# Maxima fills in pairs of the two row halves, and the scores' diagonal mask by constant rows and a select on GpSimd

### What does this kernel compute?

```python
xn = _layernorm(x)
qkv = xn @ w_attn + b_attn
scores = jnp.einsum('bqhd,bkhd->bhqk', q, k) * SCALE
rel = pos[None, :] - pos[:, None]
scores = jnp.where(rel <= 0, scores + slopes[:, None, None] * rel, -jnp.inf)
attn = jax.nn.softmax(scores, axis=-1)
s = jnp.einsum('bhqk,bkhd->bqhd', attn, v).reshape(B, S, HIDDEN) @ w_proj + b_proj
g = _silu(xn @ kernel + bias + lora_delta)
out = x + s * g
```

### Which lines change?

Each maxima fill is issued together with the same fill of the other row half (`max_pair`), matmul by matmul in turn, into two PSUM banks. Units take two and four fills in turn in place of three, and the place of the pair among the unit's other work depends on the unit's parity; VectorE's loop follows the same counts. In the FFN stage a pair follows every second k.

The scores' mask matmuls are gone. Seven constant rows in each half of q's and k's operands (`stairs`, written once by GpSimd and copied by DMA) make the product large and negative where a query's block of 16 lies before the key's block of 16 in the diagonal block; the diagonal 128 columns are a matmul with these rows, the other columns one without them. What is left in the 16 x 16 blocks on the diagonal is set to zero by a select on GpSimd in the probabilities (128 x 4 x 128), after ScalarE's exponentials and before PV. GpSimd's split of the projected q and k, which stood at the start of its step, now comes after units 3 and 7.

```diff
@@ -33,6 +33,10 @@
 NEGMAX0 = PROD + PIECES
 ROWS_MAX = NEGMAX0
 ROWS_ALL = NEGMAX0 + 2
+STAIR = 16
+STAIRS = P // STAIR - 1
+ROWS_DIAGONAL = ROWS_ALL + STAIRS
+STAIR_TOP = 2.0 ** 15
 Q_PIECES = [0, 0, 1]
 K_PIECES = [0, 1, 0]
 STACKED = 16 * 2 * (2 * len(Q_PIECES) + 1)
@@ -101,6 +105,7 @@
 
 FILL = {0: ("qk", 0), 2: ("qk", 1), 4: ("qk", 2), 6: ("qk", 3), 7: ("neg",), 8: ("v", 0), 10: ("v", 1)}
 WEIGHTS_AT = 2
+SPLIT_AT = (3, 7)
 EMPTY = {n + 1: what for n, what in FILL.items()}
 
 
@@ -115,12 +120,17 @@
     return kb >= CT * c
 
 
+def count_of(n):
+
+    return 2 * PER_UNIT // 3 * (1 + n % 2)
+
+
 def maxes_of(n, near, far):
 
-
+    at = sum(map(count_of, range(n % HALF_U)))
     if n < HALF_U:
-        return [(1, HALF_M + PER_UNIT * n + i) for i in range(PER_UNIT)] if near else []
-    return [(2, PER_UNIT * (n - HALF_U) + i) for i in range(PER_UNIT)] if far else []
+        return [(1, HALF_M + at + i) for i in range(0, count_of(n), 2)] if near else []
+    return [(2, at + i) for i in range(0, count_of(n), 2)] if far else []
 
 
 def rows_of(half, n):
@@ -484,6 +498,13 @@
                 sp.dma_start(t[RANK:RC, :, :], repeated(lbsT, 1, 4)).then_inc(s_bcat, 16)
             sp.wait_ge(s_ones, 2 * STEPS)
             stack(0, 1)
+            sp.wait_ge(s_stairs, 5)
+            for t in qks:
+                for half in range(2):
+                    to = half * HALF + ROWS_ALL
+                    for a in range(2):
+                        sp.dma_start(t[to:to + STAIRS, a, :, :].rearrange("p h (b n) -> p (h b) n", n=P),
+                                     repeated(stairs[:, a, :], 1, PAIRS * QT)).then_inc(s_stairst, 16)
             stack(0, 2)
             neg_rows(0, 0)
             vs.add(2)
@@ -703,30 +725,37 @@
                 if t == of - 1:
                     m.then_inc(s_misc, 1)
 
-            def max_part(trip, ahead, i):
+            def max_pair(trip, ahead, i):
 
                 u = ahead % STEPS
                 h, f = MAXES[i]
-                half, pair = h % 2, h // 2
+                pair = h // 2
                 if i == 0:
                     stacked.add(STACKED)
                     pe.wait_ge(s_stack, stacked.n)
-                to, at = next_bank(max_banks, s_mx_free, maxed), 0
+                to = [next_bank(max_banks, s_mx_free, maxed) for half in range(2)]
                 runs, _ = FILLS[f]
+                at = 0
                 for t, first, segments in runs:
                     w = segments * P
                     own = first + segments - 1 == t
-                    m = pe.matmul(to[:, at:at + w], q_of(u, half, ROWS_MAX, pair, t * P, (t + 1) * P),
-                                  k_of(u, half, ROWS_MAX, pair, first * P, first * P + w), start=True,
-                                  stop=not own)
+                    last = at + w == CH
+                    for half in range(2):
+                        m = pe.matmul(to[half][:, at:at + w], q_of(u, half, ROWS_MAX, pair, t * P, (t + 1) * P),
+                                      k_of(u, half, ROWS_MAX, pair, first * P, first * P + w), start=True,
+                                      stop=not own)
+                        if last and not own:
+                            m.then_inc(s_mx, 1)
                     at += w
                     if own:
-                        rows = rows_of(half, HALF)
                         for e in range(2):
                             lo = at - P + e * HALF
-                            m = pe.matmul(to[:, lo:lo + HALF], maskb[rows, e, :], identb[rows, e, e * HALF:(e + 1) * HALF],
-                                          start=False, stop=(e == 1))
-                m.then_inc(s_mx, 1)
+                            for half in range(2):
+                                rows = rows_of(half, HALF)
+                                m = pe.matmul(to[half][:, lo:lo + HALF], maskb[rows, e, :],
+                                              identb[rows, e, e * HALF:(e + 1) * HALF], start=False, stop=(e == 1))
+                                if last and e == 1:
+                                    m.then_inc(s_mx, 1)
 
             def neg_part(trip):
 
@@ -740,27 +769,21 @@
 
             def score_part(trip, u, n, pair):
 
-                first = 1 - MAXES[maxed.n % NM - 1][0] % 2
-                halves = (first, 1 - first)
-
                 c, kb = UNITS[n]
                 w = width(n)
+                if pairs.n == 0:
+                    pe.wait_ge(s_stairst, 16 * STEPS * 2 * 2)
                 if n == 0 and pair == 0:
 
                     negrows.add(NEGROWS)
                     pe.wait_ge(s_negrows, negrows.n)
 
                 pe.wait_ge(s_exp, pairs.n + 1)
-                for j in halves:
-                    m = pe.matmul(stp[pairs.n % 2][:, j, 0:w], k_of(u, j, ROWS_ALL, pair, kb * P, (kb + 1) * P),
-                                  q_of(u, j, ROWS_ALL, pair, (c + 1) * CH - w, (c + 1) * CH), start=True,
-                                  stop=not diagonal(n))
-                if diagonal(n):
-                    for e in range(2):
-                        for j in halves:
-                            rows = rows_of(j, HALF)
-                            m = pe.matmul(stp[pairs.n % 2][:, j, 0:P], identb[rows, e, :], maskb[rows, e, :],
-                                          start=False, stop=(e == 1))
+                lo, own = (c + 1) * CH - w, P if diagonal(n) else 0
+                for rows, x0, x1 in (ROWS_DIAGONAL, 0, own), (ROWS_ALL, own, w):
+                    for j in range(2) if x0 < x1 else ():
+                        m = pe.matmul(stp[pairs.n % 2][:, j, x0:x1], k_of(u, j, rows, pair, kb * P, (kb + 1) * P),
+                                      q_of(u, j, rows, pair, lo + x0, lo + x1), start=True, stop=True)
                 m.then_inc(s_scores, 1)
                 pairs.add()
 
@@ -770,7 +793,10 @@
                 w = width(n)
                 g, b = u % 2, u // 2
                 exps.add(2)
-                pe.wait_ge(s_exp, exps.n + 2)
+                if diagonal(n):
+                    pe.wait_ge(s_causal, causal.add())
+                else:
+                    pe.wait_ge(s_exp, exps.n + 2)
                 if kb == 0:
                     chunks.add()
                     pe.wait_ge(s_acc_free, chunks.n)
@@ -839,8 +865,9 @@
                     else:
                         m = pe.matmul(ring[i % 4], axT[0:RC, i * P:(i + 1) * P], bcat[g // 4][:, g % 4, :],
                                       start=False, stop=True)
-                    if todo and k < PER_FFN:
-                        max_part(0, *todo.pop(0))
+                    if todo and k < PER_FFN and k % 2:
+                        max_pair(0, *todo.pop(0))
+                        todo.pop(0)
                 m.then_inc(s_ff, 1)
                 if i in QK_AT:
                     qk_all(2, QK_AT.index(i))
@@ -872,13 +899,14 @@
                             score_part(trip, u, n + 1, pair)
                         elif plan.neg:
                             score_part(trip, (u + 1) % STEPS, 0, pair)
-                        if todo:
-                            max_part(trip, u + todo[0][0], todo.pop(0)[1])
+                        if todo and pair == 1 - n % 2:
+                            ahead, i = todo.pop(0)
+                            max_pair(trip, u + ahead, i)
                     fill(trip, u, n, plan, 0)
-                    if todo:
-                        max_part(trip, u + todo[0][0], todo.pop(0)[1])
                     fill(trip, u, n, plan, 1)
                     pv_part(trip, u, n)
+                    for ahead, i in todo:
+                        max_pair(trip, u + ahead, i)
                     fill(trip, u, n, plan, 2)
                     if last and u == 2 and n == HALF_U:
                         at_all.append(next_bank(scale_banks, s_wpp, Tally()))
@@ -1333,13 +1361,13 @@
                     if n == CT:
                         acc_out(trip, 0)
                     todo = maxes_of(n, plan.near, plan.far)
-                    for j in range(PER_UNIT):
+                    for j in range(count_of(n)):
 
                         if plan.neg and n == HALF_U:
                             for link in (0, 1) if j == 0 else (2,) if j == 1 else ():
                                 neg_part(trip, link)
                         if todo:
-                            max_part(trip, todo[j][1])
+                            max_part(trip, todo[j // 2][1] + j % 2)
                     if last and u == 1 and n == HALF_U:
                         inverse(0)
                     if last and u == 2 and n == HALF_U:
@@ -1420,16 +1448,26 @@
             hi = Tally()
             mids = Tally()
 
-            def split(trip, fills):
-
-                for c in range(CHUNKS):
-                    part = slice(c * CH, (c + 1) * CH)
-                    hi.add(fills)
-                    pool.wait_ge(s_hi, hi.n)
```

(65 more changed lines are left out.)

### Where does the old version spend its time?

How to read it: one execution, slowest core, us unless ns; L and a number is a source line. 1 busy time by engine, 2 the same in 40 slices (tenths; PEclk the granted TensorE clock), 3 DMA queues, 4 the chain that set the end, 5 groups by cost and what they waited for, 6 DMA issues and landing times.

```text
span 809.1 us, 17284 instructions
## 1 busy us (share of the span) xinstructions
PE 724.0 (89%) x7385; PEld 363.2 (45%) x7385; DVE 545.5 (67%) x919; ACT 432.3 (53%) x582; POOL 118.8 (15%) x112
## 2 busy tenths in 40 slices
PE   2589999989999999999999999999999999885597
PEld 1265633334545454545545454545545454421143
DVE  6975355635676766766676766667676678874788
ACT  4570211126676756767665666666665667676000
POOL 3645000001010201101010102101000100012400
PEclk9799999998999999999999999999999999898599
DMA  9920311310101010111101010101101021317095
GB/s 279 267 93 16 93 53 39 107 66 8 43 29 63 8 50 19 51 36 43 43 28 49 9 62 12 59 31 47 41 17 46 11 84 37 99 53 188 13 326 219
DMA packets 48180, 57.41 MB, mean 71 GB/s; under 512 B 17504, under 2 KB 24360, under 8 KB 48104
## 3 DMA queue, kind: packets, MB, share of 16 engines
q1 hardware_dynamic: 45800, 52.12, 20.8%
q10 hardware_dynamic: 2304, 4.20, 1.4%
HBM read 29.09 MB, written 9.11 MB: 47 GB/s over the span
## 4 chain that ended last, share of the span: by engine, by line
PE 69%; ACT 12%; DVE 7%; SPq 5%; DMA 3%; issue 2%; POOL 0%; POOLq 0%; ACTq 0%; DVEq 0%
PE accp L778 15%; PE fillp L719 11%; PE fillp L684 11%; ACT probs L1056 10%; PE stp L755 8%; PE stp L837 6%; PE fillp L699 6%; PE stp L762 3%; PE fillp L727 3%; DMA sc<-inv_d 2%; PE stp L907 2%; PE stp L840 2%; PE stp L817 1%; SPq L399 1%; DVE tops L1264 1%
## 5 line engine op out<-in xcount | busy, mean ns | idle before, releaser
L1264 DVE TENSOR_REDUCE tops<-fillp 128x4 f32<-128x512 f32 x576 | 373.9, 686 | 207.3 <-PE fillp L727 109.9
L1056 ACT ACTIVATE probs<-stp,exp_scale 128x1024 f32<-128x1024 f32 (+3 forms) x384 | 325.7, 896 | 31.8 <-PE stp L762 19.7
L719 PE MATMUL fillp<-qks 51*128 51x512 f16 (+3 forms) x832 | 201.1, 315 | 0.0
L778 PE MATMUL accp<-probs,va 128*32 128x512 f32 (+3 forms) x1536 | 165.4, 503 | 2.3 <-DVE raw L1300 2.3
L755 PE MATMUL stp<-qks 53*128 53x512 f16 (+3 forms) x768 | 138.8, 335 | 28.8 <-ACT probs L1056 27.9
L755 PEld LDWEIGHTS stp<-qks 53*128 53x128 f16 x768 | 40.7, 93 | 170.3 <-ACT probs L1056 107.0
L684 PE MATMUL fillp<-xs,wqks 128*128 128x256 f16 (+1 forms) x696 | 106.1, 291 | 5.3 <-POOL wqks L1448 5.3
L727 PE MATMUL fillp<-identb,maskb 64*128 64x64 bf16 x1024 | 97.8, 189 | 0.0
L960 ACT ACTIVATE qk<-fillp,bqk,qk_back 128x256 f32<-128x256 f32 (+1 forms) x58 | 33.9, 585 | 106.4 <-PE fillp L684 102.4
L719 PEld LDWEIGHTS fillp<-qks 51*128 51x128 f16 x832 | 70.5, 93 | 38.4 <-issue 22.4
L727 PEld LDWEIGHTS fillp<-identb,maskb 64*128 64x128 bf16 x1024 | 79.2, 96 | 17.8 <-issue 0.9
(11 more groups left out here) (140 smaller groups left out, 508.8 us busy)
## 6 DMA issues: line engine op xcount, KB each, us to landing
qks<-pieces SPq DMA_DIRECT2D x192, 64.0 KB
probs<-in_L_attn_hidden_states SPq DMA_DIRECT2D x5, 1024.0 KB, 9.8
g_d<-probs ACTq DMA_DIRECT2D x16, 256.0 KB, 2.0
att<-raw SPq DMA_DIRECT2D x32, 128.0 KB
sc<-inv_d SPq DMA_DIRECT2D x8, 512.0 KB
out<-probs SPq DMA_DIRECT2D x12, 256.0 KB, 3.1
wqk<-w_qk SPq DMA_DIRECT2D x8, 256.0 KB, 3.0
va<-g_d SPq DMA_DIRECT2D x2, 1024.0 KB, 17.7
```

The source lines that it names most:

```text
L719: m = pe.matmul(to[:, at:at + w], q_of(u, half, ROWS_MAX, pair, t * P, (t + 1) * P), k_of(u, half, ROWS_MAX, pair, first * P, first * P + ...
L778: m = pe.matmul(accp[VC * h:VC * (h + 1), CH - w:CH], va[b][:, kb, g * HG + h, :], probs[(exps.n // 2 - 1) % 3][:, h, 0:w], start=(kb == 0 ...
L1056: act.activation(buf[:, 2 * pair:2 * pair + 2, 0:w], stp[i % 2][:, :, 0:w], ACT.Exp, scale=exp_scale[:, 0:1]).then_inc(s_exp, 1)
L1264: dve.tensor_reduce(tops[:, at:at + CT], bank[:, :].rearrange("p (s n) -> p s n", n=P), AX.X, ALU.max)\
```

### How long did it take before?

| | |
|---|---|
| median of 3 runs | 809.81 us (809.42 to 811.82) |
| the profiled execution | 810.91 us, span 809.1 us |
| TensorE (PE) busy | 724.0 us, 89% |
| VectorE (DVE) busy | 545.5 us, 67% |
| ScalarE (ACT) busy | 432.3 us, 53% |
| GpSimd (POOL) busy | 118.8 us, 15% |
| share of PE in the chain that ended last | 69% |
| share of ACT, of DVE in it | 12%, 7% |

### What was expected?

TensorE, 96% busy, was taken to bound the attention steps. Savings of 28 less 3, plus 32, less 20 given back, made 37 us, with some 3 us more in the FFN stage: about 770 us, range 745 to 800.

### Faster or slower?

Run time stayed within half a per cent, up by 0.27%.

The change brought nothing: 813.11 us median (810.39 to 817.53, 20 runs) against 811.14 us (808.96 to 812.93, 20 runs) of the kernel before in the same comparison, a ratio of 1.0027 (95% interval 1.0017 to 1.0036). The profiled execution took 813.29 us, its span is 811.6 us.

What follows compares the result with a forecast made beforehand.

Steps and rivals of the forecast that it cites:

- TensorE bounds the attention steps: Attention steps: TensorE is busy 96% of the time, VectorE and ScalarE about 68%, so work leaving TensorE's queue shortens the path.
- The scores' mask matmuls: 25 us net: Diagonal scores: removing mask matmuls, 256 times 0.11 us, saves 28 us; separate matmuls for first blocks cost 3 us.
- The fills in pairs: 24 to 40 us: Attention units: maxima fills overlapping in two row halves save 0.15 to 0.25 us in each of about 160 units.
- The FFN stage ahead of the steps, put at 3 us: FFN stage, before the attention steps: some 3 us more gained.
- Given back: 15 us for the banks: PSUM banks: a pair takes two of three, so TensorE waits 0.2 us a unit, 30 us less what other waits hide.
- Given back: 5 us for the select: GpSimd, between exponentials and PV: the new select is mostly hidden by scores issued a unit ahead, costing 5 us.
- The strongest way to slower: Four diagonal units a step without projection fill: select over 2 us delays PV 64 times 1 to 1.5 us; slower 0.14.

### Why was the prediction wrong?

Forecast was 770 us, with 745 to 800 as the range; the change left the time where it was, 813.1 against 811.1 us. **The main cause: TensorE's work fell as forecast, and the waits that the change brings with it cost as much again.** With the reduces that empty the PSUM banks cut to a quarter of their columns the changed kernel took 773.7 us, without the select 790.2 us, and with both 752.6 us, against 813.1 us. So bank waits cost 39 us and the select 23 us. The 39 us hold whatever else shorter reduces free on VectorE: the kernel before wasn't run with them, but its fills waited for VectorE for only 0.8 us in 500, against 25.8 us in the changed kernel.

- *TensorE bounds the attention steps, so what leaves its queue shortens the path.* True of the kernel before (96% busy), but only while nothing else stands close behind. The changed kernel's TensorE is 85% busy and a step as long as before, 36.66 us against 36.69.
- *The scores' mask matmuls: 25 us net.* About right as work: with the mask changed alone TensorE is busy 94.17% of steps of 35.99 us, 33.9 us against 35.4, so 1.5 us less in each of 16 steps, 24 us. Of it 0.7 us a step arrived.
- *The fills in pairs: 24 to 40 us.* Undersized as work: with the pairs alone TensorE is busy 32.1 us a step, 3.3 less, and 54 us less in the whole kernel (669.9 against 724.0). Of it 0.56 us a step arrived. The FFN stage ahead of the steps, put at 3 us, gained 11 us, as it did with the pairs alone: the one place where the gain stayed.
- *Given back: 15 us for the banks.* This is the step that failed, a factor of 2.6 too small against the 39 us measured. The mechanism was named and mis-sized: it was counted as 0.2 us a unit less what other waits hide. The trace shows 0.76 us before the pair that follows two pairs, and the projection fill then waits for the second bank of the pair before. VectorE isn't short of time, 67% busy before and after: it sits idle until a pair arrives and then has two reduces to do at once. Three single fills spread over a unit let it reduce one bank while TensorE fills the next; two fills at once leave one spare bank, and the engines take turns. A ring of four banks was not tried. The Trainium skill, TensorEngine Tiling, "Gotcha 1: PSUM Pressure", says that different row tiles write to different PSUM banks. The changed kernel does this: its pair takes two of three banks, and with the pairs alone the fills wait 24.0 us between 200 and 700 us.
- *Given back: 5 us for the select.* Mis-sized too, at 23 us. The select was judged against a 1.156 us row and takes 0.635 us, so its length isn't the fault. What was missed is the chain before it: ScalarE empties a projection fill (0.51 us), then takes the second exponential (0.78 us), then comes the select (0.65 us), and by then TensorE, which the pairs have made early, stands before PV (0.41 us at a unit of 384 queries). With the mask changed alone, and TensorE later by the single fills, PV waited 2.3 us in 500; with pairs as well, 16.5 us. A steady step takes 36.13 us with the pairs alone, 36.66 us with the select too, and 35.6 us when only the select is left out again. So the two parts together give less than either alone: 798.5 us for the pairs, 809.1 us for the mask, 813.1 us for both.
- *What the prediction didn't see: the end.* The last three steps grew from 98.0 to 109.5 us. GpSimd takes its queue in order, and selects stand in it until the last unit. Three differences that it had finished before VectorE's last normalisation now run beside it, and that takes 21.9 us in place of 15.9; without the select it is 15.9 us again. Of the remaining 5.5 us, 4.7 arise before the copy that ends the second of these steps: that part takes 58.6 us before, 60.3 us with the mask alone, 61.9 us with the pairs alone and 63.3 us with both, so each part of the change has its share. The pairs' share goes with one wait, PV for VectorE's copy of the accumulator: 2.3 us there before and with the mask alone, 5.5 us with the pairs and with both, 1.9 us with short reduces, where the part takes 56.5 us. Without the select it took 65.2 us in its only trace, at a granted clock of 0.87 where the others have 0.92 to 0.94; what the clock adds isn't separated.
- *The strongest way to slower: a select of over 2 us, PV waits 64 times 1 to 1.5 us, 825 us.* The wait of PV for the select exists, but not because the select is long. The terms didn't add up to 825 us either: 770 us with the select's 5 us taken out and 64 to 96 us put in is 829 to 861 us.

With the select left out and the reduces cut, a step takes 33.47 us with TensorE 90.7% busy; of TensorE's idle time that is left, 28.6 us in 400 are scores that wait for ScalarE's exponentials.

### What carries over to other kernels?

Before work is taken off the engine that bounds a kernel, count what the faster schedule asks of the buffers: two matmuls side by side need two banks at one moment, and with three banks in turn the engine that empties them has to keep up with each pair, not only on average (here it was 67% busy, and the waits for it cost 39 us). An operation put between two engines is to be priced by the chain that ends at it (here an eviction and an exponential on ScalarE) and by what already stands in its engine's queue, here GpSimd's work of the last stage, and not by its own duration. And a change in two parts is best timed in its parts: here the pairs alone were 1.7% faster and the mask alone 0.5%, and together they gave nothing.

### What was not expected of the hardware?

GpSimd's subtractions hold VectorE up. In the kernel before, GpSimd takes a difference of 128x1024 out of SBUF from 746.65 us on, and the same VectorE operation takes 0.81 us free of it and 2.49 us beside it (timelines of GpSimd and VectorE before):

```profile
746.65 3.03 POOL L1493 TENSOR_TENSOR xs<-att,xs 128x1024 f16<-128x1024 f32 x1 [11.46 <-DVE xs L1391]
```

```profile
745.03 0.81 DVE L1388 TENSOR_SCALAR att<-att,scale,bvs 128x1024 f32<-128x1024 f32 x1
...
747.74 2.49 DVE L1388 TENSOR_SCALAR att<-att,scale,bvs 128x1024 f32<-128x1024 f32 x1
```

The Trainium skill, SBUF — State Buffer, "SBUF: two separate sides", says that a VectorE operation in a two-port mode, or one with two SBUF inputs beside a GpSimd operation that reads SBUF, shares a pair of ports with GpSimd as an exclusive lock, and that the loser waits for the whole instruction. The trace fits: the operation of 747.74 us ends at 750.23 us, 0.55 us after GpSimd's. GpSimd's own subtraction takes 3.03 us here and 2.13 us at 733.05 us, where VectorE is idle. In the attention steps nothing of the kind is seen: the reduces, which read PSUM, take 0.685 us with GpSimd 26% busy and 0.686 us with it 12% busy.

Nor was it expected that more work would shorten anything. With some 5 us of mask matmuls put back in the last three steps, the stretch behind the second step's last copy took 43.9 us instead of 46.2 us. TensorE's 20 us from 720 us on show a granted clock of 1.00 and 170 matmuls in 15.20 busy us, against 0.78 and 132 in 16.40 without them. It is one trace of each, and the whole kernel took 811.6 us against 813.1 us.
